# Perceiver block on 8 cores: 400-key chunks for the first context, a 128-row third term, the query path moved, score tiles in pairs

## The chip, the cores and the metric

The kernel runs on the 8 cores of one Trainium2 chip. Every core runs the same program on its own two of the 16 batch entries (the last, grouped stage gives each core its own pair of weight matrices); nothing is exchanged. The metric is the device time of the slowest core in microseconds.

## The reference

x is (16, 64, 256), the context (16, 1601, 192); all is float32.

```python
x = x + xattn(layernorm(x), ctx)   # q = x@q_w+q_b; k, v = split(ctx@kv_w+kv_b); 16 heads of 16; softmax over 1601 keys; @proj_w+proj_b
x = x + attn(layernorm(x))         # causal self-attention over 64 rows, rotary, RMS-normed q and k, 16 heads; @W_proj.T
x = x + ffn(layernorm(x))          # per group of 128 rows: (x@W1[g].T+b1[g])@W2[g].T+b2[g]
```

## The kernel before

**Split products.** Keys and values need near-float32 precision from bfloat16 matmuls. Each operand is held as a high half and a low half (value minus high half). The 192 context columns are 128 main rows and 64 rest rows. In HBM the rest rows lie twice, in partitions 0 to 63 and 64 to 127; on the chip `ctx_hl` holds three planes for each context b: 0 the main rows' high half, 1 the rest rows (partitions 0 to 63 the high half, 64 to 127 the low half), 2 the main rows' low half. A product is five matmuls into one PSUM bank (`TERMS`, L618); the third, `wkv_lo` times the rest rows' high half, runs over 64 rows.

**Units.** A k unit is one chunk of keys (512, 512, 512, 65) for one half g of the 256 key columns: five matmuls (L632), then ScalarE writes `k_hi` with the bias (L466), then VectorE `k_lo` (L928), which frees the bank. A v unit is two tiles of 128 keys, ten matmuls of 256 columns (L643); ScalarE copies it to `v_ones` (L454). k and v units take the four banks K0 to K3 in turn (`KV_ORDER`). SP copies k_hi and k_lo by DMA (`stack_k`, L327; twelve DMAs for each half of a context's keys, three for each j of four, a j being two of the eight head pairs) into `k_stack`, 96 rows high, plus two rows of ones that GpSimd sets (L401). An a unit is the scores of one head pair over half of the keys (L659); VectorE takes their maximum (L952). From the maxima come two more rows of `q_stack` (transposes L668, copy L495), and then a b tile gives shifted scores with keys on the partitions (L678), ScalarE takes exp into `probs` (L505, two buffers), and a pv tile adds up probs times values (L695, sixteen heads, columns of 32). a and b work takes banks S0 to S2 in turn.

**Order.** Each engine's order is written out by hand, with waits on semaphores between engines. TensorE: `WARM` matmuls on zeros; the k units of context 0, with the transposes of the normed x (L726) behind the first two; the query product (L771); `KV_FIRST`, with `q_select` (L707) behind its first unit; `PHASE_X`: the a units of context 0, each with the next of the list `_kv` behind it; the value bias row (L783) and the `MAX_FILL` units; `PHASE_YZ`: stage Y, b tile, a unit(s) of context 1 and pv tile of context 0 for each of 13 tiles, and stage Z, b(1, t+2) then pv(1, t); then the tail (output projection, self-attention, feed-forward), in which matmuls on the feed-forward weights (L741) fill gaps.

SP issues all DMAs in one order: key weights, context 0 in three loads, small arrays, x, constants, value weights between them, query weights, context 1 in three loads (each waits until context 0's part of `ctx_f` has been read), then the stacks and the later weights. ScalarE converts context 0 (L454), VectorE subtracts for plane 2 (L919), GpSimd for the lower part of plane 1 (L368); GpSimd splits all of context 1 alone (L376, L379, L368).

```python
KV_FIRST = [("v", 0, 0), ("v", 0, 1), ("k", 1, 0), ("k", 1, 1), ("v", 0, 2), ("v", 0, 3), ("v", 0, 4)]
TERMS = [(wkv_hi, 0, 0, P), (wkv_lo, 0, 0, P), (wkv_lo, 1, 1, 64), (wkv_hi, 0, 2, P), (wkv_hi, 1, 1, P)]
```

Of the kernel before, what the change touches and what calls it, by code (L numbers as in the profile page):

```python
# [1241 lines left out]
```

## Time and profile before

| what | value |
|---|---|
| median of 3 runs | 124.33 us (124.04 to 125.39) |
| the profiled execution | 125.49 us |
| span of its slowest core | 123.4 us |
| busy in the span: PE, DVE, ACT, POOL | 114.0, 80.2, 63.8, 43.9 us |
| DMA | 13.64 MB, 41.7% of 16 engines' span |

PE is TensorE, PEld its weight loads (a row of its own, as they overlap matmuls), DVE VectorE, ACT ScalarE, POOL GpSimd, SP the engine that issues the DMAs. The median and the profiled execution differ, so a sum made on the trace is carried over to the median by that difference. L632 is line 632 of the kernel.

### The profile page before, as it was taken

Reading aid. Unit: us, or ns where it says so; the run is one execution under the profiler, and the core shown is the slowest. Engines: PE = TensorE matmul, PEld = TensorE weight load, DVE = VectorE, ACT = ScalarE, POOL = GpSimd, SP = SyncE. Lnnn points to the kernel's source line nnn. Section 1 sums busy time; section 2 is a strip of 40 time slices with the busy share of each in tenths; the row PEclk is TensorE's granted clock in tenths of the full one; section 3 lists DMA queues with packets and bytes.
Section 4 is the critical chain, followed back from the end, with each engine's and each line's share of the span. In section 5 each row is a group of like instructions: output and inputs, shape, how many; then the busy total and the mean of one; then the engine's idle time right before and its main releaser. Section 6 shows DMA issues by size and latency. Waiting matters only on the chain.

```text
span 123.4 us, 3625 instructions; the slowest of 8 cores (120.1 to 123.4 us)
## 1 busy us (share of the span) xinstructions
PE 114.0 (92%) x1575; PEld 70.6 (57%) x1578; DVE 80.2 (65%) x131; ACT 63.8 (52%) x97; POOL 43.9 (36%) x40
## 2 busy tenths in 40 slices
PE   6957499999999999999999999899999999999990
PEld 2311123644544435555566767688887698777870
DVE  0223997754067988878877778079993649684641
ACT  4234637574434333134856756988899312576210
POOL 1015999999999900002439600000000007100010
PEclk9999859999999999999999999999999999985999
DMA  2999667886854899999910000000000000000001
GB/s 86 167 273 303 242 169 179 213 183 138 243 121 94 218 356 282 224 239 323 237 40 5 8 0 5 5 0 5 5 5 5 0 0 0 0 5 0 0 0 43
DMA packets 7503, 13.64 MB, mean 111 GB/s; under 512 B 1216, under 2 KB 3136, under 8 KB 7232
## 3 DMA queue, kind: packets, MB, share of 16 engines
q1 hardware_dynamic: 7488, 13.42, 41.7%
q8 instruction: 12, 0.20, 0.7%
q14 instruction: 3, 0.02, 0.1%
HBM read 8.37 MB, written 0.13 MB: 69 GB/s over the span
## 4 chain that ended last, share of the span: by engine, by line
PE 67%; issue 13%; DMA 6%; DVE 5%; ACT 3%; SPq 2%; POOL 1%; POOLq 1%; DVEq 0%; ACTq 0%
PE o_ps L695 12%; PE s_ps L678 10%; PE s_ps L643 10%; PE s_ps L659 9%; DMA ctx_f<-ctx 6%; PE m_ps L632 5%; PE o_ps L643 5%; PE s_ps L632 4%; PE o_ps L632 3%; ACT probs L505 3%; PE m_ps L643 1%; DVE xn L913 1%; PE m_ps L741 1%; ACT ctx_hl L454 1%; PE m_ps L668 1%
## 5 line engine op out<-in xcount | busy, mean ns | idle before, releaser
L952 DVE TENSOR_REDUCE max_part<-s_ps 128x1 f32<-128x1024 f32 (+1 forms) x32 | 30.6, 986 | 8.4 <-PE s_ps L659 8.4
L505 ACT ACTIVATE probs<-s_ps 128x1024 f32<-128x1024 f32 (+1 forms) x26 | 26.4, 1023 | 7.8 <-PE s_ps L678 6.5
L362 POOL TENSOR_TENSOR rstd<-rstd,mhalf 128x1 f32<-128x1 f32 x3 | 1.8, 595 | 47.1 <-DVE rstd L909 47.1
L695 PE MATMUL o_ps<-probs,v_ones 128*32 128x64 f32 (+1 forms) x832 | 17.0, 222 | 0.5 <-ACT probs L505 0.4
L695 PEld LDWEIGHTS o_ps<-probs,v_ones 128*32 128x32 f32 (+1 forms) x832 | 12.8, 109 | 5.8 <-issue 3.3
L678 PE MATMUL s_ps<-q_stack,k_flat 98*128 98x128 bf16 (+1 forms) x208 | 15.9, 220 | 0.2
L659 PE MATMUL s_ps<-k_flat,q_stack 96*128 96x512 bf16 x64 | 15.1, 334 | 0.2 <-ACT probs L505 0.2
L678 PEld LDWEIGHTS s_ps<-q_stack,k_flat 98*128 98x128 bf16 (+1 forms) x208 | 11.8, 99 | 2.9 <-ACT probs L505 0.6
L368 POOL TENSOR_TENSOR ctx_hl<-ctx_f,ctx_hl 64x512 bf16<-64x512 f32 (+1 forms) x6 | 8.1, 1345 | 9.2 <-ACT ctx_hl L454 8.9
L401 POOL MEMSET k_flat<- 2x6404 f32 x2 | 10.9, 5430 | 0.1
L454 ACT ACTIVATE v_ones<-s_ps 128x512 f32<-128x512 f32 x8 | 4.8, 600 | 8.8 <-PE s_ps L643 8.7
L643 PE MATMUL s_ps<-wkv_hi,ctx_hl 128*128 128x256 bf16 x48 | 9.2, 276 | 0.0
L643 PE MATMUL s_ps<-wkv_lo,ctx_hl 128*128 128x256 bf16 (+1 forms) x32 | 7.8, 276 | 0.0
L632 PE MATMUL s_ps<-ctx_hl,wkv_hi 128*128 128x512 bf16 (+1 forms) x19 | 5.6, 354 | 1.9 <-ACT ctx_hl L454 1.4
L759 PE MATMUL s_ps<-warm 128*128 128x512 bf16 x20 | 6.1, 477 | 1.2 <-DVE warm L981 1.2
L454 ACT ACTIVATE ctx_hl<-ctx_f 128x1024 bf16<-128x1024 f32 (+1 forms) x3 | 3.3, 1096 | 6.5 <-DMA ctx_f<-ctx 6.5
L659 PEld LDWEIGHTS s_ps<-k_flat,q_stack 96*128 96x128 bf16 x64 | 5.1, 98 | 2.5 <-ACT probs L505 0.4
L919 DVE TENSOR_TENSOR ctx_hl<-ctx_f,ctx_hl 128x512 bf16<-128x512 f32 (+1 forms) x3 | 3.2, 1076 | 5.0 <-ACT ctx_hl L454 5.0
L466 ACT ACTIVATE k_hi<-s_ps,small_sb 128x512 bf16<-128x512 f32 (+1 forms) x7 | 4.3, 632 | 3.0 <-PE s_ps L632 2.9
L423 POOL TENSOR_TENSOR xb<-x_sb,xb 128x256 f32<-128x256 f32 x1 | 0.7, 723 | 14.4 <-DVE xb L1011 14.4
L466 ACT ACTIVATE k_hi<-m_ps,small_sb 128x512 bf16<-128x512 f32 (+1 forms) x6 | 3.4, 564 | 4.3 <-PE m_ps L632 4.3
L928 DVE SCALAR_TENSOR_TENSOR k_lo<-s_ps,small_sb,k_hi 128x512 bf16<-128x512 f32 (+1 forms) x7 | 4.6, 677 | 1.4 <-ACT k_hi L466 1.4
(177 smaller groups left out, 197.7 us busy)
## 6 DMA issues: line engine op xcount, KB each, us to landing
ctx_f<-ctx SPq DMA_DIRECT2D x4, 512.0 KB, 6.0
k_flat<-k_hi SPq DMA_DIRECT2D x16, 128.0 KB, 4.7
ctx_f<-ctx SPq DMA_DIRECT2D x2, 577.0 KB, 7.6
k_flat<-k_hi SPq DMA_DIRECT2D x16, 72.1 KB, 3.1
k_flat<-k_lo SPq DMA_DIRECT2D x8, 128.0 KB, 4.1
ctx_f<-w SPq DMA_DIRECT2D x1, 1024.0 KB, 6.8
w2T_sb<-w2T SPq DMA_DIRECT2D x1, 1024.0 KB, 11.4
wkqv_sb<-wkqvT SPq DMA_DIRECT2D x1, 768.0 KB, 7.8
```

The source lines that it names most:

```text
L368: nc.gpsimd.tensor_tensor(ctx_hl[64:P, b, 1, k0:k1], ctx_f[64:P, 1, k0:k1], ctx_hl[64:P, b, 1, k0:k1], ALU.subtract).then_inc(rest_done[b], 1)
L401: nc.gpsimd.memset(k_flat[STACK:STACKM, b, :].bitcast(F32), BF16_ONES).then_inc(fills, 1)
L454: return nc.scalar.activation(dst, src, ACT.Copy)
L466: nc.scalar.activation(k_hi[:, b, g, at], slot(("k", b, u))[2][:, 0:keys], ACT.Identity, bias=k_bias[:, g:g + 1]).then_inc(khi_done, 1)
L505: nc.scalar.activation(probs[0:rows, i % 2, :], bank[0:rows, :], ACT.Exp).then_inc(free[name], 1)
L632: mm = pe.matmul(bank[:, 0:keys], w[0:rows, 0, wi, P * g:P * g + P], ctx_hl[0:rows, b, at, CHUNK * c:CHUNK * c + keys], start=(m == 0), st ...
L643: mm = pe.matmul(bank[0:keys, C * j:C * j + C], ctx_hl[0:rows, b, at, P * t:P * t + keys], w[0:rows, 1, wi, :], start=(m == 0), stop=(m == ...
L659: mm = pe.matmul(bank[:, at:at + w], lhs, k_stack[0:STACK, b, pair, HALF * half + at:HALF * half + at + w], start=True, stop=True)
L678: mm = pe.matmul(bank[0:keys, P * pair:P * pair + P], k_stack[:, b, pair, P * t:P * t + keys], q_stack[:, b, pair, :, :].rearrange("r h n ...
L695: mm = pe.matmul(o_ps[32 * j:32 * j + 32, N * g:N * g + N], v_ones[0:keys, b, t, VW * h:VW * h + 32], probs[0:keys, i % 2, N * h:N * h + N ...
L759: pe.matmul(s_ps[0][:, 0:CHUNK], warm[:, 0:P], warm[:, :], start=True, stop=True)
L952: V.tensor_reduce(max_part[:, pair, half:half + 1], bank[:, 0:HALF_KEYS[half]], AX.X, ALU.max).then_inc(free[name], 1)
```

## The change

Context 0 is loaded in four chunks (400, 400, 400, 401 keys), main rows and rest rows by separate DMAs, the rest rows once (64 partitions). GpSimd makes the rest rows' high half and the main rows' low half; VectorE makes the rest rows' low half, written to partitions 64 to 127; ScalarE makes the main rows' high half alone. Key units of context 0 run in pairs of one chunk, term by term, each term waiting only for its own plane. All chunks and score halves now cut at 400 and 800 keys. The third term runs over 128 rows, so it multiplies `wkv_lo` by the rest rows' low half too. `WARM` is 14, not 20. x's statistics, its transposes and the query product come behind the key units, with value units between; `KV_FIRST` is four v units, and all k units of context 1 stand in `PHASE_X`. The a units go j by j, and wait for the three stack DMAs of their j. Context 1's loads stand between the stack DMAs of context 0; w1 and w2T before context 1's second half of stacks, the other late weights behind it. Stage Z runs two b tiles, then two pv tiles, and `probs` has three buffers. GpSimd sets context 1's rows of ones after the value bias row. Some semaphores are joined.

```diff
-CHUNKS = -(-S // CHUNK)
-HALF = 2 * CHUNK
+BANK_COLS = 512
+CHUNK_AT = [(0, 400), (400, 800), (800, 1200), (1200, S)]
+CHUNKS = len(CHUNK_AT)
+HALF = 800
 VW = HD + 1
...
+PROBS = 3
...
-A_UNITS = [(half, pair) for half in range(2) for pair in range(PAIRS)]
+A_UNITS = [(half, 4 * g + j) for half in range(2) for j in range(PAIRS // 2) for g in range(2)]
...
-WARM = 20
+WARM = 14
...
+KV_FIRST = [("v", 0, u) for u in range(4)]
...
+_kv = [("v", 0, u) for u in range(4, 7)] + [("k", 1, u) for u in range(len(K_UNITS))] + [("v", 1, u) for u in V_UNITS]
+KV_PER_A = [1] * len(A_UNITS)
...
-for _t in range(KT):
-    if _t + 2 < KT:
-        PHASE_YZ.append(("b", 1, _t + 2))
+for _t in range(0, KT, 2):
+    PHASE_YZ += [("b", 1, _u) for _u in (_t + 2, _t + 3) if _u < KT]
     if _t == KT - 1:
         PHASE_YZ.append(("b12",))
-    PHASE_YZ.append(("pv", 1, _t))
+    PHASE_YZ += [("pv", 1, _u) for _u in (_t, _t + 1) if _u < KT]
...
+        def stack_ready(engine, b, half, j):
+            if half:
+                engine.wait_ge(stack_last_in[b][j], 16 * STACK_DMAS)
+            else:
+                engine.wait_ge(stack_first_in[j], 16 * STACK_DMAS * (b + 1))
...
-            def stack_k(b, units, k0, k1, there):
+            def load_ctx0(i):
+                k0, k1 = CHUNK_AT[i]
+                sp.dma_start(ctx_f[:, 0, k0:k1], ctx[0][:, 0, k0:k1]).then_inc(ctx_main_in[i], 16)
+                sp.dma_start(ctx_f[0:64, 1, k0:k1], ctx[0][0:64, 1, k0:k1]).then_inc(ctx_rest_in[i], 16)
+            def load_ctx1(i):
+                sp.wait_ge(lo_done[0], i + 1)
+                sp.wait_ge(rest_done[0], i + 1)
+                k0, k1 = CHUNK_AT[i]
+                sp.dma_start(ctx_f[:, :, k0:k1], ctx[1][:, :, k0:k1]).then_inc(ctx_main_in[i], 16)
...
+            def stack_k(b, half, j):
+                k0, k1 = (0, HALF) if half == 0 else (HALF, S)
+                for part, src in enumerate((k_hi, k_lo, k_hi)):
+                    both = k_stack[32 * part:32 * part + 32, b, :, k0:k1].rearrange("r (g a) s -> r g a s", g=2)
+                    sp.dma_start(both[:, :, j, :], src[32 * j:32 * j + 32, b, :, k0:k1]
+                                 ).then_inc(stack_last_in[b][j] if half else stack_first_in[j], 16)
...
             sp.dma_start(wkv_f[:, 0, :, :], wkv_k).then_inc(wkv_in[0], 16)
-            load_ctx(0, 0)
+            load_ctx0(0)
             sp.dma_start(small_sb[:, :], small).then_inc(small_in, 16)
+            for i in range(1, CHUNKS):
+                load_ctx0(i)
             sp.dma_start(x_sb[:, :], x).then_inc(x_in, 16)
-            load_ctx(0, 1)
             sp.dma_start(const_sb[:, :], consts).then_inc(const_in, 16)
             sp.dma_start(wkv_f[:, 1, :, :], wkv_v).then_inc(wkv_in[1], 16)
-            load_ctx(0, 2)
             sp.dma_start(wq_sb[:, :, :], wq).then_inc(wq_in, 16)
-            for i in range(len(CTX_AT)):
-                load_ctx(1, i)
-            stack_k(0, STACK_K[0], 0, HALF, stack_in[0][0])
+            keys_ready(0, STACK_K[0])
+            stack_k(0, 0, 0)
+            load_ctx1(0)
+            stack_k(0, 0, 1)
+            load_ctx1(1)
+            stack_k(0, 0, 2)
+            load_ctx1(2)
+            stack_k(0, 0, 3)
+            load_ctx1(3)
+            keys_ready(0, STACK_K[1])
+            for j in range(PAIRS // 2):
+                stack_k(0, 1, j)
             sp.dma_start(wp_sb[:, :, :], wp).then_inc(wp_in, 16)
             sp.dma_start(rows_sb[:, :], rows).then_inc(rows_in, 16)
-            stack_k(0, STACK_K[1], HALF, S, stack_in[0][1])
-            sp.wait_ge(lo_done[1], len(CTX_AT))
-            sp.wait_ge(rest_done[1], len(CTX_AT))
+            keys_ready(1, STACK_K[0])
+            for j in range(PAIRS // 2):
+                stack_k(1, 0, j)
+            sp.wait_ge(lo_done[1], CHUNKS)
+            sp.wait_ge(rest_done[1], CHUNKS)
             sp.dma_start(w1_sb, w1).then_inc(w12_in, 16)
             sp.dma_start(w2T_sb, w2T).then_inc(w12_in, 16)
-            stack_k(1, STACK_K[0], 0, HALF, stack_in[1][0])
+            keys_ready(1, STACK_K[1])
+            for j in range(PAIRS // 2):
+                stack_k(1, 1, j)
             sp.dma_start(wkqv_sb[:, :, :], wkqvT).then_inc(wkqv_in, 16)
             sp.dma_start(wprojT_sb[:, :, :], wprojT).then_inc(wprojT_in, 16)
             sp.dma_start(wproj_sb[:, :, :], wproj).then_inc(wproj_in, 16)
-            stack_k(1, STACK_K[1], HALF, S, stack_in[1][1])
             sp.wait_ge(done["y_out"], 1)
             sp.dma_start(out, y_out[:, :]).then_inc(out_sent, 16)
...
+            def rest_high(i):
+                k0, k1 = CHUNK_AT[i]
+                pool.wait_ge(ctx_rest_in[i], 16)
+                nc.gpsimd.tensor_scalar(ctx_hl[0:64, 0, 1, k0:k1], ctx_f[0:64, 1, k0:k1], 1.0, 0.0, ALU.mult, ALU.add
+                                        ).then_inc(rest_hi_done, 1)
+            def low(i):
+                k0, k1 = CHUNK_AT[i]
+                pool.wait_ge(hi_done[0], i + 1)
+                nc.gpsimd.tensor_tensor(ctx_hl[:, 0, 2, k0:k1], ctx_f[:, 0, k0:k1], ctx_hl[:, 0, 0, k0:k1],
+                                        ALU.subtract).then_inc(lo_done[0], 1)
...
-                k0, k1 = CTX_AT[i]
-                pool.wait_ge(ctx_in[i], 32)
+                k0, k1 = CHUNK_AT[i]
+                pool.wait_ge(ctx_main_in[i], 32)
+                if i:
+                    pool.wait_ge(rest_done[1], i)
...
+                nc.gpsimd.tensor_tensor(ctx_hl[64:P, 1, 1, k0:k1], ctx_f[64:P, 1, k0:k1], ctx_hl[64:P, 1, 1, k0:k1],
+                                        ALU.subtract).then_inc(rest_done[1], 1)
 
...
-            pool.wait_ge(fills, 1)
-            rest(0, 0)
-            root(0)
-            pool.wait_ge(done["rstd0"], 1)
-            rest(0, 1)
             nc.gpsimd.memset(heads[:, :, :, HD], 1.0).then_inc(fills, 1)
             nc.gpsimd.memset(v_ones[:, :, :, H * VW:VROW], 0.0).then_inc(fills, 1)
             nc.gpsimd.memset(max_hl[:, :, :], 0.0).then_inc(fills, 1)
-            pool.wait_ge(fills, 4)
-            rest(0, 2)
-            split(0)
-            split(1)
-            split(2)
-            for b in range(2):
-                nc.gpsimd.memset(k_flat[STACK:STACKM, b, :].bitcast(F32), BF16_ONES).then_inc(fills, 1)
-                pool.wait_ge(fills, 5 + b)
-            nc.gpsimd.memset(v_diag[:, :, :], 0.0).then_inc(fills, 1)
-            nc.gpsimd.memset(k_wide[:, :], 0.0).then_inc(fills, 1)
+            for i in range(CHUNKS):
+                rest_high(i)
+                low(i)
+            root(0)
             nc.gpsimd.memset(ones[:, :], 1.0).then_inc(fills, 1)
...
+            for i in range(CHUNKS):
+                split(i)
+            pool.wait_ge(rest_done[1], CHUNKS)
+            nc.gpsimd.memset(k_flat[STACK:STACKM, 0, :].bitcast(F32), BF16_ONES).then_inc(fills, 1)
+            pool.wait_ge(fills, FILLS)
             pool.wait_ge(small_in, 16)
...
+            pool.wait_ge(done["vb_rows"], 2)
+            nc.gpsimd.memset(k_flat[STACK:STACKM, 1, :].bitcast(F32), BF16_ONES).then_inc(fills, 1)
+            pool.wait_ge(fills, FILLS + 1)
+            nc.gpsimd.memset(v_diag[:, :, :], 0.0).then_inc(fills, 1)
+            nc.gpsimd.memset(k_wide[:, :], 0.0).then_inc(fills, 1)
...
-                copy(ctx_hl[:, 0, 0:2, k0:k1], ctx_f[:, :, k0:k1]).then_inc(hi_done[0], 1)
+                k0, k1 = CHUNK_AT[i]
+                act.wait_ge(ctx_main_in[i], 16)
+                copy(ctx_hl[:, 0, 0, k0:k1], ctx_f[:, 0, k0:k1]).then_inc(hi_done[0], 1)
...
+                if i >= PROBS:
+                    act.wait_ge(pv_done, i - PROBS + 1)
+                nc.scalar.activation(probs[0:rows, i % PROBS, :], bank[0:rows, :], ACT.Exp).then_inc(free[name], 1)
...
             hi(1)
+            hi(2)
             act.wait_ge(small_in, 16)
             k_unit(0, 0)
             k_unit(0, 1)
-            hi(2)
+            hi(3)
             k_unit(0, 2)
-            act.wait_ge(done["xT0_ps"], 1)
-            copy(xT[:, :, :], two(s_ps[1])).then_inc(done["xT0"], 1)
             k_unit(0, 3)
             wkv_high(1)
             for u in range(4, len(K_UNITS)):
                 k_unit(0, u)
+            act.wait_ge(fills, 3)
+            v_unit(0, 0)
+            act.wait_ge(done["xT0_ps"], 1)
+            copy(xT[:, :, :], two(s_ps[1])).then_inc(done["xT0"], 1)
+            v_unit(0, 1)
+            q_high()
+            v_unit(0, 2)
             act.wait_ge(const_in, 16)
-            act.wait_ge(fills, 3)
-            q_high()
...
+            MAIN_TERMS = [(wkv_hi, 0, 0), (wkv_lo, 0, 0)]
+            REST_TERMS = [(wkv_lo, 1, 1), (wkv_hi, 1, 1)]
+            LOW_TERMS = [(wkv_hi, 0, 2)]
+            TERMS = MAIN_TERMS + REST_TERMS + LOW_TERMS
+            def k_terms(b, u, bank, terms, start=False, stop=False):
+                c, g = K_UNITS[u]
+                k0, k1 = CHUNK_AT[c]
+                for m, (w, wi, at) in enumerate(terms):
+                    mm = pe.matmul(bank[:, 0:k1 - k0], w[:, 0, wi, P * g:P * g + P], ctx_hl[:, b, at, k0:k1],
+                                   start=start and m == 0, stop=stop and m == len(terms) - 1)
+                return mm
...
+            def k_pair(c):
+                u = 2 * c
+                pe.wait_ge(hi_done[0], c + 1)
+                banks = [wait_free(("k", 0, u + g)) for g in range(2)]
+                for g in range(2):
+                    k_terms(0, u + g, banks[g], MAIN_TERMS[:1], start=True)
+                if c == 0:
+                    pe.wait_ge(wkv_lo_done, 1)
+                for g in range(2):
+                    k_terms(0, u + g, banks[g], MAIN_TERMS[1:])
+                pe.wait_ge(rest_done[0], c + 1)
+                for g in range(2):
+                    k_terms(0, u + g, banks[g], REST_TERMS)
+                pe.wait_ge(lo_done[0], c + 1)
+                for g in range(2):
+                    k_terms(0, u + g, banks[g], LOW_TERMS, stop=True).then_inc(k_done, 1)
...
-                mm.then_inc(k_done, 1)
+                c, _ = K_UNITS[u]
+                pe.wait_ge(hi_done[b], c + 1)
+                pe.wait_ge(rest_done[b], c + 1)
+                pe.wait_ge(lo_done[b], c + 1)
+                k_terms(b, u, wait_free(("k", b, u)), TERMS, start=True, stop=True).then_inc(k_done, 1)
...
-                if pair == 0:
-                    pe.wait_ge(stack_in[b][half], 16 * STACK_DMAS)
+                if pair < PAIRS // 2:
+                    stack_ready(pe, b, half, pair)
...
                     pe.wait_ge(max_rows, b + 1)
+                    pe.wait_ge(fills, FILLS + b)
...
             pe.wait_ge(wkv_hi_done, 1)
-            k_unit(0, 0)
-            k_unit(0, 1)
+            for c in range(CHUNKS):
+                k_pair(c)
+            pe.wait_ge(wkv_hi_done, 2)
+            pe.wait_ge(wkv_lo_done, 2)
+            run(KV_FIRST[0])
             pe.wait_ge(const_in, 16)
             turn2(s_ps[1], xn, "xn0", "xT0_ps")
-            for u in range(2, len(K_UNITS)):
-                k_unit(0, u)
+            run(KV_FIRST[1])
...
+            run(KV_FIRST[2])
             q_select()
-            for what in KV_FIRST[1:] + PHASE_X:
+            for what in KV_FIRST[3:] + PHASE_X:
                 run(what)
...
+            def rest_low(i):
+                k0, k1 = CHUNK_AT[i]
+                dve.wait_ge(rest_hi_done, i + 1)
+                V.tensor_tensor(ctx_hl[64:P, 0, 1, k0:k1], ctx_f[0:64, 1, k0:k1], ctx_hl[0:64, 0, 1, k0:k1],
+                                ALU.subtract).then_inc(rest_done[0], 1)
...
             wkv_low(0)
-            lo(0)
-            dve.wait_ge(x_in, 16)
-            norm(0, x_sb[:, :], None)
-            lo(1)
-            normed(0, x_sb[:, :])
+            rest_low(0)
+            rest_low(1)
+            rest_low(2)
             dve.wait_ge(small_in, 16)
             k_unit(0, 0)
             k_unit(0, 1)
+            rest_low(3)
+            dve.wait_ge(x_in, 16)
+            norm(0, x_sb[:, :], None)
+            k_unit(0, 2)
+            k_unit(0, 3)
+            wkv_low(1)
+            normed(0, x_sb[:, :])
+            for u in range(4, len(K_UNITS)):
+                k_unit(0, u)
             dve.wait_ge(const_in, 16)
             V.tensor_copy(identb[:, :], ident).then_inc(done["identb"], 1)
             V.tensor_copy(causal_b[:, :], causal).then_inc(done["causal_b"], 1)
-            lo(2)
-            k_unit(0, 2)
-            k_unit(0, 3)
-            wkv_low(1)
-            for u in range(4, len(K_UNITS)):
-                k_unit(0, u)
```

## Rows read from the trace of the kernel before

**Rows 1.** Cores: span and mean granted TensorE clock.
```profile
core 0: 120.6 us, clock 1.000
...
core 4: 123.4 us, clock 0.972
```

**Rows 2.** Windows, core 4: busy us and count by engine, granted clock, DMA.
```profile
10.00:15.00 5.00, 2.71 (x11) 0.88 (x11) 3.29 (x6) 2.92 (x4) 3.70 (x6) 0.98 0.88 281
15.00:20.00 5.00, 5.00 (x15) 1.31 (x14) 3.99 (x7) 2.81 (x6) 4.67 (x5) 0.68 0.60 142
```

**Rows 3.** Chain of waits, in time: start us, us, what.
```profile
13.96 0.41 PE s_ps L726 x2
...
33.67 0.43 PE s_ps L659 x2
34.11 1.29 PE m_ps L632 x5
...
52.92 1.51 PE m_ps L643 x10
...
54.94 0.51 PE s_ps L783 x2
...
59.12 0.55 PE s_ps L678 x8
...
80.78 1.00 PE s_ps L678 x16
...
82.36 0.55 PE s_ps L678 x8
82.92 0.58 PE o_ps L695 x32
...
95.67 0.76 PE m_ps L741 x6
```

**Rows 4.** Weight loads by shape: busy us, mean ns, idle time before them.
```profile
L643 PEld LDWEIGHTS s_ps<-wkv_lo,ctx_hl 128*128 128x128 bf16 x16 | 1.6, 98 | 0.6
...
L643 PEld LDWEIGHTS s_ps<-wkv_lo,ctx_hl 64*128 64x128 bf16 x16 | 1.5, 93 | 3.4 <-issue 3.4
```

**Rows 5.** Timeline of ScalarE, first context load used.
```profile
7.48 1.06 ACT L454 ACTIVATE ctx_hl<-ctx_f 128x1024 bf16<-128x1024 f32 x1 [2.96 <-DMA ctx_f<-ctx]
```

**Rows 6.** All that touches tile ctx_f: ns min/median/max, starts.
```profile
L368 POOL TENSOR_TENSOR ctx_hl<-ctx_f,ctx_hl x6: 1155/1284/1597, 8.7 to 27.6; 64x512 bf16<-64x512 f32 x4, 64x577 bf16<-64x577 f32 x2
...
L919 DVE TENSOR_TENSOR ctx_hl<-ctx_f,ctx_hl x3: 692/693/1843, 8.6 to 15.7; 128x512 bf16<-128x512 f32 x2, 128x577 bf16<-128x577 f32 x1
L376 POOL TENSOR_SCALAR ctx_hl<-ctx_f x3: 1162/1368/1435, 17.1 to 25.0; 128x1024 bf16<-128x1024 f32 x2, 128x1154 bf16<-128x1154 f32 x1
L379 POOL TENSOR_TENSOR ctx_hl<-ctx_f,ctx_hl x3: 1174/1176/1287, 18.6 to 26.3; 128x512 bf16<-128x512 f32 x2, 128x577 bf16<-128x577 f32 x1
...
DMA to landing us min/median/max: 5.1/6.3/9.5
```

**Rows 7.** ScalarE's groups by shape.
```profile
L466 ACT ACTIVATE k_hi<-s_ps,small_sb 128x512 bf16<-128x512 f32 x6 | 4.0, 685 | 3.0 <-PE s_ps L632 2.9
```

**Rows 8.** VectorE's groups by shape.
```profile
L952 DVE TENSOR_REDUCE max_part<-s_ps 128x1 f32<-128x1024 f32 x16 | 19.2, 1219 | 5.2 <-PE s_ps L659 5.2
L952 DVE TENSOR_REDUCE max_part<-s_ps 128x1 f32<-128x577 f32 x16 | 11.5, 753 | 3.2 <-PE s_ps L659 3.2
L928 DVE SCALAR_TENSOR_TENSOR k_lo<-s_ps,small_sb,k_hi 128x512 bf16<-128x512 f32 x6 | 4.3, 743 | 1.4 <-ACT k_hi L466 1.4
```

**Rows 9.** The stack DMAs on SP's queue: ns min/median/max; us to landing.
```profile
L327 SPq DMA_DIRECT2D k_flat<-k_hi x32: 586/597/2109, 20.1 to 60.4; - x32
...
DMA to landing us min/median/max: 2.1/3.5/8.1
```

**Rows 10.** Timeline of ScalarE, last stage of scores.
```profile
81.37 13.53 ACT L505 ACTIVATE probs<-s_ps 128x1024 f32<-128x1024 f32 x12 [0.39 <-PE s_ps L678]
```

**Rows 11.** Timeline of VectorE ahead of the tail.
```profile
91.20 2.29 DVE L1035 TENSOR_TENSOR w2T_sb<-ctx_f,w2T_sb 128x2048 bf16<-128x2048 f32 x1
```

More of the change, by code:

```diff
@@ L149, in build @@
         mhalf = sb("mhalf", [P, 1])
-        warm = sb("warm", [P, CHUNK], BF16)
+        warm = sb("warm", [P, BANK_COLS], BF16)
         rope_w = sb("rope_w", [P, 2, 2, HD])
@@ L264, in build @@
             sem(n) for n in ("wp_in", "wkqv_in", "wprojT_in", "wproj_in", "w12_in"))
-        ctx_in = [sem(f"ctx_in{c}") for c in range(3)]
-        stack_in = [[sem(f"stack_in{b}{half}") for half in range(2)] for b in range(2)]
+        ctx_main_in = [sem(f"ctx_main_in{c}") for c in range(CHUNKS)]
+        ctx_rest_in = [sem(f"ctx_rest_in{c}") for c in range(CHUNKS)]
+        stack_first_in = [sem(f"stack_first_in{j}") for j in range(PAIRS // 2)]
+        stack_last_in = [[sem(f"stack_last_in{b}{j}") for j in range(PAIRS // 2)] for b in range(2)]
         out_sent = sem("out_sent")
@@ L323, in stack_k @@
                     sp.wait_ge(free[name], n + 1)
-                for j in range(PAIRS // 2):
-                    for part, src in enumerate((k_hi, k_lo, k_hi)):
-                        both = k_stack[32 * part:32 * part + 32, b, :, k0:k1].rearrange("r (g a) s -> r g a s", g=2)
-                        sp.dma_start(both[:, :, j, :], src[32 * j:32 * j + 32, b, :, k0:k1]).then_inc(there, 16)
+            def stack_k(b, half, j):
[4 more added lines that the diff above has]
+                                 ).then_inc(stack_last_in[b][j] if half else stack_first_in[j], 16)
@@ L430, in _ @@
             pool.wait_ge(w12_in, 32)
-            for half in range(2):
-                pool.wait_ge(stack_in[1][half], 16 * STACK_DMAS)
+            for j in range(PAIRS // 2):
+                stack_ready(pool, 1, 0, j)
+                stack_ready(pool, 1, 1, j)
             nc.gpsimd.tensor_scalar(w2_hl[:, 0, :, :], w2T_sb, 1.0, 0.0, ALU.mult, ALU.add).then_inc(done["w2_hl"], 1)
@@ L527, in _ @@
                 k_unit(0, u)
+            act.wait_ge(fills, 3)
[5 more added lines that the diff above has]
+            v_unit(0, 2)
             act.wait_ge(const_in, 16)
-            act.wait_ge(fills, 3)
-            q_high()
-            for what in KV_FIRST + PHASE_X + MAX_FILL[:1]:
+            q_stacked()
+            for what in KV_FIRST[3:] + PHASE_X + MAX_FILL[:1]:
                 if what[0] == "k":
@@ L535, in _ @@
                     v_unit(*what[1:])
-                if what == KV_FIRST[0]:
-                    q_stacked()
             max_row(0)
@@ L641, in v_unit @@
                     keys = tile_keys(t)
-                    for m, (w, wi, at, rows) in enumerate(TERMS):
-                        mm = pe.matmul(bank[0:keys, C * j:C * j + C], ctx_hl[0:rows, b, at, P * t:P * t + keys],
-                                       w[0:rows, 1, wi, :], start=(m == 0), stop=(m == len(TERMS) - 1))
+                    for m, (w, wi, at) in enumerate(TERMS):
+                        mm = pe.matmul(bank[0:keys, C * j:C * j + C], ctx_hl[:, b, at, P * t:P * t + keys],
+                                       w[:, 1, wi, :], start=(m == 0), stop=(m == len(TERMS) - 1))
                 mm.then_inc(v_done, 1)
@@ L656, in a_unit @@
                 lhs = q_stack[0:STACK, b, pair, :, :].rearrange("r h n -> r (h n)")
-                for at in range(0, HALF_KEYS[half], CHUNK):
-                    w = min(CHUNK, HALF_KEYS[half] - at)
+                for at in range(0, HALF_KEYS[half], BANK_COLS):
+                    w = min(BANK_COLS, HALF_KEYS[half] - at)
                     mm = pe.matmul(bank[:, at:at + w], lhs,
```

112 lines of the change are left out of this document (30 added, 82 removed).

## The prediction

> **What bounds the kernel now.** I first read the spans and clocks of the cores: the profiled core is the slowest, at a mean granted clock of 0.972, and a core at 1.000 is 2.8 us shorter [rows 1]. Its windows show TensorE busy 2.71 of 5 us at 10 to 15 us, and 5.00 of 5 afterwards, at a granted clock of 0.68 in the first such window (that is, partly at 1.2 GHz instead of 2.4) and 1.00 after it [rows 2]. The chain of waits says the rest: from 13.96 us on nearly every piece is TensorE work, laid end to end through the key, value and score units [rows 3]. So two things can shorten this kernel: a start that feeds TensorE earlier, and less TensorE time in the units behind it. The profiled execution took 125.49 us, its span 123.4, so 2.1 us lie around the span; the median of the runs shown is 1.16 us below that execution.
>
> **A hidden cost in the five-term units.** A value unit of two tiles is ten matmuls of 256 columns in 1.51 us; a key unit is five of 512 columns in 1.29 us [rows 3]. At 2.4 GHz the columns alone take 10 x 107 ns = 1.07 us and 5 x 213 ns = 1.07 us. Both have 0.22 us too much per group of five. The weight-load groups place it: the sixteen loads over 64 rows have 3.4 us of idle time before them, 0.21 us each, while the equally many 128-row loads of the same tensor have 0.6 us together [rows 4]. So TensorE runs dry once per group, ahead of the 64-row third term. With the third term over 128 rows I take a tile at 5 x 107 = 0.535 us, a two-tile unit at 1.07 us, and a 400-key unit at 5 x 167 = 0.835 us. Bounds: the whole 0.22 us goes, or none of it does. The Trainium skill speaks on both sides here. TensorEngine Tiling (Array Packing), section Key Properties, says that a change of tiling mode drains TensorE, and the rows agree with it. TensorE: Matmul & The Clock Gate, in its rules for kernel authors, says that a matmul over few rows takes the same time as one over 128; taken alone that would leave each unit as it is, which is the second rival below.
>
> **Step 1, the start: a(0,0) from 33.5 to about 23.4 us.** Today a 512-key chunk waits for both row groups: ScalarE converts it at 7.48 us [rows 5], and TensorE stands or goes slowly until the transpose of x at 13.96 [rows 3]. The new first load is 200 KB and not 512; I estimate it usable at 5.4 us (no earlier than 4.5, no later than 7.5). WARM 14 ends the warm matmuls near 5.9 us, so nothing is queued in front. Then GpSimd has two operations per chunk. From its rows: converting 1024 columns takes 1.37 us (median), so 400 take 0.55; a 128x512 subtraction takes 1.18, so 128x400 takes 0.92 [rows 6]. I take 1.1 for the latter, as subtractions on VectorE and GpSimd at once stretch: of VectorE's three the 128x577 one took 1.84 us and the 128x512 ones 0.69, and GpSimd's over 64 rows range from 1.16 to 1.60 [rows 6]. With 0.1 us of handovers that is 1.75 us per chunk, four chunks from 6.0: 13.0 us. In the Trainium skill, SBUF — State Buffer, section Who interferes with whom, the two engines lock one port pair against each other for a whole instruction; the 1.84 us above is what that looks like here.
>
> GpSimd is not the last to let go, though. Eight key units use four banks, so pair 2 waits until VectorE has read pair 0. ScalarE reads a 400-key unit in about 0.6 us (0.69 for 512 [rows 7]) and VectorE in 0.63 (0.743 for 512, less 112 columns at 1.04 ns, the slope between its maxima over 1024 and 577 [rows 8]). VectorE's order is three subtractions (the third about 10.5 us), units 0 and 1 (11.7), the fourth subtraction (12.4), the statistics (13.2), units 2 and 3 (14.5). So pair 2 runs 11.7 to 13.4, pair 3 from 14.5 to 16.2 (ten matmuls of 167 ns are 1.67 us). Then v00 (17.3), transpose (17.7), v01 (18.8), the query product of 1.0 (19.8), v02 (20.9), selection 0.6 behind the query's low part (21.7), v03 (22.8); the query stack on VectorE and ScalarE takes 1.7 from 21.7, so a(0,0) comes at 23.4. Moving the query path behind the key units costs two exposed waits of some 0.3 and 0.6 us, both in these numbers. Gain 10.1 us; bounds 6 (a chunk at 2.6 us on GpSimd, and a slow clock) and 12.5 (banks never waited for, all units behind GpSimd's 13.0).
>
> **Step 2, the feed of the score units.** Each stack DMA costs the SP queue 0.60 us, and about 0.63 with the gap behind it [rows 9]. Context 1's loads now stand behind the stacks of context 0, which wait for VectorE's unit 3 (14.5 us). Three DMAs make one j, so j = 0 is issued by 16.5 and lands 3.5 us later (median [rows 9]) to 5, by 21.5, before 23.4; today all twelve must land before the first score unit. Each further j with its context load is 2.6 us of SP; the score units ask for one j in 2.8 to 3.0 us. Context 1's last chunk is issued at 24.9 and lands 6.3 us later (median [rows 6]) at 31; GpSimd then needs 3.0 us a chunk (800 columns converted, two subtractions) and ends at 34 to 35.4, and TensorE asks for the last at 35.3. Slack of 0 to 2 us all along, at no cost in the sum; price without it in the first rival.
>
> **Step 3, the score stretch of context 0.** Today 21.27 us, from 33.67 to 54.94 [rows 3]. New: sixteen score units, three value units (five tiles), eight key units, five value units (ten tiles). A score unit over 800 keys is 0.34 us of TensorE; its maximum on VectorE is 0.98 (1.219 for 1024, 0.753 for 577 [rows 8]), overlapping to 0.94. In the value part TensorE bounds: 1.41 us a step. In the key part VectorE bounds: 0.94 + 0.57 = 1.51 a step against 0.34 + 0.835 = 1.18. Sum: 3.7 + 8 x 1.51 + 5 x 1.41, less about 1 us of lead that the two score banks give = 21.8. So +0.5, although TensorE's own work would be 20.2 us: here most of what is saved by the third term turns into waiting for VectorE. Three units more stand in this stretch than today, and three fewer (four, not seven) ahead of it in step 1.
>
> **Step 4, up to b(0,0).** Today 54.94 to 59.12, 4.18 us [rows 3]. New: 0.51 + 1.07 + 0.34 + 0.45 (turn), then ScalarE's row copy 1.02 and handovers: 3.5. Gain 0.7. The rows of ones in k_flat (one memset for context 0) and vb_rows are done by about 42.7 on GpSimd, needed at 45.
>
> **Step 5, stage Y.** 13 tiles at the same work; two score units in one step now cost VectorE 1.88 us against 1.81 on TensorE: +0.2.
>
> **Step 6, the pairs of tiles.** One tile is 1.14 us of TensorE (0.55 + 0.58); two score tiles in a row took 1.00 [rows 3], 0.10 less. Twelve exps in a row took 13.53 us [rows 10] at TensorE's pace; ScalarE alone needs 1.02 plus about 0.05 each. TensorE falls to about 1.08 a tile, ScalarE stands at 1.07: both bind, gain 0.8 us, between 0.3 and 1.2. The third probs buffer only makes this possible. The tail from 95.67 on [rows 3] is unchanged; VectorE's split of w1 ends at 93.49 [rows 11], 2 us ahead of it, which covers the 0.8. The joined semaphores of the norms cost nothing.
>
> **Sum.** -10.1 + 0.5 - 0.7 + 0.2 - 0.8 = -10.9 on the profiled execution: 114.6. Its start ran at the low clock and my timeline has none; TensorE is still half idle there, so I add 1.0: 115.6. Less the 1.16 us to the median: **114.4 us**.
>
> **Rivals.**
> - *The feed sets the pace.* If transfers land as the slowest did, 8.1 us after issue [rows 9], step 2's slack is overdrawn by 3 us on the stacks or by as much on context 1's chunks: 117.4. For it: over 17 us, 4.1 MB must move. Against: one j now suffices.
> - *The dry spots stay* (they belong to the switch of weights, not to the row count). Eight tiles ahead of the score stretch 1.8, eleven to fifteen in it about 3.0, three behind it 0.7: 5.5 more, 119.9. Against: the 128-row loads of the same tensor have none [rows 4].
> - *Slower: the low clock.* TensorE idles in the start and is busy 78% of the key part of step 3 (1.18 of 1.51). Before the low-clock window now stands the idle one [rows 2]. If the clock stayed at 1.2 GHz from the start through step 3, its 27 us of work there would take 27 more: about 140 at worst. From about 20 us at the low level on (10 lost) the gain is gone. Against: today the low clock cost 1.6 us once (0.32 of a 5 us window [rows 2]), and TensorE has no long pause afterwards.
> - *The start runs ideally*, bounded by GpSimd alone, and VectorE lags less: 111.
>
> **How the numbers follow.** Forecast, 111.5 to 116.5: 0.62. Late feed, to 119: 0.18. Dry spots stay: 0.07. Under 111.5: 0.07. Low clock or another stall that costs more than 10 us: 0.04; what is left, 0.02, lies near no change. The range 111 to 119 leaves out less than 2 in 10. About 1% is what a measurement can tell from no change. Faster 0.94, same 0.02, slower 0.04.
>
> **What would show it.** Two-tile value units of 1.07 us and no idle time before the third term's loads (right), or 1.5 (wrong). a(0,0) near 23.4, with waits for VectorE's reads of pairs 0 and 1 ahead of it. In the key part TensorE waiting for max_part; in the value part not. Waits for a DMA ahead of score units, or for context 1's split, would show the first rival; windows at clock 0.5 behind 20 us the third. Exps spaced at 1.05 to 1.08 us in stage Z.

## The result, and the profile after

The changed kernel took 123.37 us (median of 21 runs, 122.02 to 125.29); the kernel before, 125.15 us over its 21 runs beside them. The ratio is 0.9868 (95% interval 0.9830 to 0.9905): 1.3% faster, where 8% was forecast, and outside the range of 111 to 119 us. The profiled execution took 123.38 us, its span 121.6, so 1.8 us lie around it.

First the cores (span, mean granted clock of TensorE), which answer to [rows 1]. The profiled core is again the slowest, and the fastest is again one near 1.000. The cores now lie between 115.1 and 121.6 us, before between 120.1 and 123.4: the mean fell more than the slowest, which sets the time.

```profile
core 3: 116.6 us, clock 0.985
core 4: 121.6 us, clock 0.958
...
core 7: 115.1 us, clock 0.998
```

The chain of waits of core 4 answers to [rows 3] (start us, us, what). "issue" is time in which the engine waited for nothing that the profile shows.

```profile
8.63 1.44 DVE ctx_hl L971
10.07 1.75 issue
11.82 1.31 DVE ctx_hl L971
13.17 1.19 DVE k_lo L979 x2
14.50 3.49 PE s_ps L659 x10
...
28.13 0.50 PE s_ps L710 x2
28.62 1.09 PE s_ps L694 x10
...
33.91 0.64 DVE k_lo L979
34.55 0.90 DVE max_part L1003
...
50.14 0.43 PE s_ps L835 x2
...
53.56 0.64 PE s_ps L730 x8
...
60.49 3.14 issue
...
64.83 0.67 PE s_ps L710 x2
65.49 1.01 PE o_ps L747 x32
...
91.95 1.02 PE o_ps L747 x63
92.97 1.09 issue
```

A value unit of two tiles is now 1.09 us and not 1.51: the dry spots ahead of the third term are gone. The three "issue" pieces and the 3.49 us for ten matmuls that should take 1.67 are where the gain went. The first piece is no pause: the 1.44 us from 8.63 on and the 1.75 behind them are one VectorE subtraction, of 3.27 us. Core 4's windows, in the columns of [rows 2], show what stood beside them.

```profile
10.00:15.00 5.00, 1.70 (x8) 0.79 (x9) 4.91 (x6) 2.05 (x5) 2.70 (x3) 0.85 0.47 128
15.00:20.00 5.00, 5.00 (x16) 2.23 (x15) 3.93 (x9) 1.09 (x2) 0.71 (x2) 0.50 0.24 54
...
55.00:60.00 5.00, 4.70 (x128) 3.28 (x128) 3.54 (x4) 3.26 (x5) 0.00 (x0) 1.00 1.00 281
60.00:65.00 5.00, 1.86 (x43) 1.20 (x42) 0.99 (x1) 1.11 (x2) 0.00 (x0) 0.97 1.07 263
65.00:70.00 5.00, 5.00 (x96) 3.18 (x98) 2.33 (x3) 2.60 (x3) 2.98 (x2) 0.69 0.38 148
```

At 15 to 20 us the granted clock is 0.50 throughout, the 1.2 GHz level, after a window in which TensorE was busy 1.70 of 5 us (2.71 before the change, [rows 2]). At 60 to 65 us TensorE is busy 1.86 of 5 us while the DMA engines are full (1.07), and the next window is partly at the low clock (0.69). The timeline of TensorE places that second gap in the middle of one tile's 32 matmuls, where no wait stands:

```profile
60.19 0.30 PE L747 MATMUL o_ps<-probs,v_ones 128*32 128x64 f32 x5
63.64 0.64 PE L747 MATMUL o_ps<-probs,v_ones 128*32 128x64 f32 x27 [3.14 <-issue]
```

The balance by the prediction's steps, core 4, in us (b12, line 768, stands ahead of the last pv tile). The last column is the mean change of all eight cores:

| stretch | before | after | change | forecast | mean change |
|---|---|---|---|---|---|
| start to a(0,0) | 33.5 | 28.1 | -5.4 | -10.1 | -6.8 |
| score stretch, to line 835 | 21.3 | 22.0 | +0.7 | +0.5 | +0.7 |
| line 835 to b(0,0) | 4.2 | 3.4 | -0.8 | -0.7 | +0.2 |
| b(0,0) to b12 (stages Y and Z) | 35.3 | 40.7 | +5.4 | -0.6 | +3.1 |
| b12 to the end | 29.0 | 27.3 | -1.7 | 0 | -0.4 |
| span | 123.4 | 121.6 | -1.8 | | -3.1 |

The 1.7 us at the end are no effect of an edit: core 4 of the kernel before had a granted clock of 0.66 at 110 to 115 us, and 1.00 there now. The stretch b(0,0) to b12 took the same 35.3 us on all cores before, and 35.5 to 40.8 us after. The miss on the profiled execution, 7.8 us (123.4 against 115.6), is then: start 4.7, less the 1.0 I had allowed for the clock; stages Y and Z 6.0; the score stretch and step 4 together 0.1; the end -1.7; around the span -0.3.

### The profile page after: what moved, and what is told of

Read it like the earlier page. It is cut to its first block, busy times and chain, and to the rows that moved or that the text cites. A ratio compares the mean times of both kernels' runs of the same rounds, so it can differ in the third digit from the quotient of the medians.

```text
span 121.6 us, 3647 instructions; the slowest of 8 cores (115.1 to 121.6 us)
## 1 busy us (share of the span) xinstructions
PE 106.4 (88%) x1572; PEld 74.4 (61%) x1572; DVE 81.1 (67%) x132; ACT 61.6 (51%) x98; POOL 45.1 (37%) x48
## 4 chain that ended last, share of the span: by engine, by line
PE 51%; DVE 19%; issue 17%; DMA 4%; ACT 4%; SPq 2%; POOL 1%; POOLq 1%; DVEq 0%
PE o_ps L747 11%; PE s_ps L730 9%; DVE max_part L1003 8%; PE s_ps L710 7%; PE s_ps L694 6%; DMA ctx_f<-ctx 4%; DVE k_lo L979 3%; PE s_ps L659 3%; DVE ctx_hl L971 2%; PE o_ps L659 2%; PE m_ps L659 2%; PE m_ps L694 2%; ACT probs L534 2%; DVE q_stack L994 1%; PE o_ps L694 1%
## 5 line engine op out<-in xcount | busy, mean ns | idle before, releaser
L1003 DVE TENSOR_REDUCE max_part<-s_ps 128x1 f32<-128x800 f32 (+1 forms) x32 | 30.9, 989 | 12.2 <-PE s_ps L710 12.2
L534 ACT ACTIVATE probs<-s_ps 128x1024 f32<-128x1024 f32 (+1 forms) x26 | 25.6, 1028 | 12.2 <-PE s_ps L730 12.0
L710 PE MATMUL s_ps<-k_flat,q_stack 96*128 96x512 bf16 x64 | 16.6, 346 | 1.5 <-DVE q_stack L994 0.6
L659 PE MATMUL s_ps<-ctx_hl,wkv_hi 128*128 128x400 bf16 (+1 forms) x24 | 7.4, 382 | 1.3 <-DVE k_lo L979 1.3
L971 DVE TENSOR_TENSOR ctx_hl<-ctx_f,ctx_hl 64x400 bf16<-64x400 f32 (+1 forms) x4 | 6.4, 1615 | 2.5 <-POOL ctx_hl L389 2.4
L495 ACT ACTIVATE k_hi<-s_ps,small_sb 128x400 bf16<-128x400 f32 (+1 forms) x8 | 4.6, 594 | 5.9 <-PE s_ps L659 5.9
L456 POOL TENSOR_TENSOR ctx_hl<-wkqv_sb 128x512 f32<-128x512 f32 x1 | 1.3, 1262 | 14.9 <-DMA wkqv_sb<-wkqvT 14.9
L405 POOL TENSOR_SCALAR ctx_hl<-ctx_f 128x800 bf16<-128x800 f32 (+1 forms) x4 | 3.4, 861 | 8.1 <-DMA ctx_f<-ctx 7.8
L495 ACT ACTIVATE k_hi<-o_ps,small_sb 128x400 bf16<-128x400 f32 (+1 forms) x4 | 2.4, 598 | 6.2 <-PE o_ps L659 6.2
L694 PE MATMUL s_ps<-wkv_lo,ctx_hl 128*128 128x256 bf16 x28 | 5.3, 272 | 0.0
L979 DVE SCALAR_TENSOR_TENSOR k_lo<-s_ps,small_sb,k_hi 128x400 bf16<-128x400 f32 (+1 forms) x8 | 4.9, 632 | 0.5 <-ACT k_hi L495 0.5
```

Source lines behind the costliest of these rows:

```text
L495: nc.scalar.activation(k_hi[:, b, g, k0:k1], slot(("k", b, u))[2][:, 0:k1 - k0], ACT.Identity, bias=k_bias[:, g:g + 1]).then_inc(khi_done, 1)
L534: nc.scalar.activation(probs[0:rows, i % PROBS, :], bank[0:rows, :], ACT.Exp).then_inc(free[name], 1)
L659: mm = pe.matmul(bank[:, 0:k1 - k0], w[:, 0, wi, P * g:P * g + P], ctx_hl[:, b, at, k0:k1], start=start and m == 0, stop=stop and m == len ...
L694: mm = pe.matmul(bank[0:keys, C * j:C * j + C], ctx_hl[:, b, at, P * t:P * t + keys], w[:, 1, wi, :], start=(m == 0), stop=(m == len(TERMS ...
L710: mm = pe.matmul(bank[:, at:at + w], lhs, k_stack[0:STACK, b, pair, HALF * half + at:HALF * half + at + w], start=True, stop=True)
L971: V.tensor_tensor(ctx_hl[64:P, 0, 1, k0:k1], ctx_f[0:64, 1, k0:k1], ctx_hl[0:64, 0, 1, k0:k1], ALU.subtract).then_inc(rest_done[0], 1)
```

## The experiments

Four kernels ran, on one chip with shared runs of the kernel before (median 125.59 us). The ratios below are against it. Four more were planned and not run; what they would have told is named at the end of this section. Two theories stood against each other for stages Y and Z. The theory of late instructions: TensorE stands because its own instructions, which also come by DMA, are late behind data. Its rival: the stall belongs to a place in the program, whatever the DMA engines do.

**1. The changed kernel, with its five late weight loads held back until five tiles of stage Y are done.**

```diff
-            sp.dma_start(w1_sb, w1).then_inc(w12_in, 16)
-            sp.dma_start(w2T_sb, w2T).then_inc(w12_in, 16)
...
+            sp.wait_ge(pv_done, 5)
+            sp.dma_start(w1_sb, w1).then_inc(w12_in, 16)
+            sp.dma_start(w2T_sb, w2T).then_inc(w12_in, 16)
```

> The changed kernel, with the five late weight loads (w1, w2T, wkqvT, wprojT, wproj, 3.3 MB) issued only once the fifth pv tile is done, about 64 us. Theory A (TensorE's instructions arrive through the same 16 DMA engines, and stage Y asks for them while data keeps these busy): the idle stretch of 0.5 to 3.1 us inside a pv tile near 60 us and the one at the maxima's transposes near 49 us shrink to under 0.5 us, from the first b tile to the bias sum (L768 in the changed kernel) takes 36 us or less on every core instead of 35.5 to 40.7, and the kernel is 2 to 3.5 us faster than the changed one, near 120.5. Theory B (the stall belongs to the place in the code, whatever the DMA engines do): it stays at 2 to 3 us at the same pv tile, and the time stays at 123.4.

Measured: 123.53 us, ratio 0.9803 (0.9723 to 0.9884), not told apart from the changed kernel's 0.9868. No core stands at 60 us any more; they stand at 68 to 76 us, for 0.6 to 2.4 us, where the loads now run. From b(0,0) to b12 the mean of the cores is 38.2 us, against 38.5: the stall moved and was not removed. One core had neither a late start nor a low clock, and it comes near the forecast: core 2, span 113.2 us, clock 1.000, 36.4 us from b(0,0) to b12. Its chain, with one end-of-stage stall left:

```profile
49.43 0.63 PE s_ps L731 x8
...
83.96 1.02 PE o_ps L748 x63
84.98 0.68 issue
```

Core 1 of the same run shows the other outcome. It stands 1.06 and 2.4 us between 68 and 76 us, and its window behind that is at the low clock (0.55):

```profile
65.00:70.00 5.00, 3.94 (x103) 2.71 (x93) 4.10 (x7) 2.05 (x2) 0.00 (x0) 1.00 0.99 254
...
75.00:80.00 5.00, 4.42 (x84) 4.05 (x87) 3.21 (x4) 1.94 (x2) 4.78 (x2) 0.55 0.01 3
```

**2. The kernel before, with the same five loads held back until two score tiles of stage Y are done.** That kernel had no such stall.

```diff
+            stack_k(1, STACK_K[0], 0, HALF, stack_in[1][0])
+            stack_k(1, STACK_K[1], HALF, S, stack_in[1][1])
+            sp.wait_ge(b_done, 2)
...
-            stack_k(1, STACK_K[0], 0, HALF, stack_in[1][0])
...
-            stack_k(1, STACK_K[1], HALF, S, stack_in[1][1])
```

> The kernel before, with the same five weight loads held until its second b tile is done (about 60.5 us), so that 3.3 MB keep the DMA engines busy from 61 to about 73 us, in its stage Y, which has no stall today. Theory A: stalls of 1 to 3 us appear inside TensorE's sequences of stage Y, and the kernel is 1.5 to 4 us slower than before. Theory B (place in the code): no stall, time as before within 1 us, as nothing needs these weights before 80 us.

Measured: 130.95 us, ratio 1.0401 (1.0320 to 1.0483), slower. From b(0,0) to b12 the mean is 40.2 us, against 35.3. Every core now has stalls inside its tiles. Here core 6, timeline and then window:

```profile
67.53 0.31 PE L696 MATMUL o_ps<-probs,v_ones 128*32 128x64 f32 x7
70.26 0.58 PE L696 MATMUL o_ps<-probs,v_ones 128*32 128x64 f32 x25 [2.42 <-issue]
```
```profile
65.00:70.00 5.00, 2.84 (x63) 1.73 (x59) 3.16 (x3) 2.12 (x3) 0.00 (x0) 1.00 1.01 308
```

None of the change's edits is in this kernel, so none of them is needed for the stall: DMA traffic beside the dense tiles is enough. That settles against the rival.

**What the DMA records say of both.** The table of queues of the changed kernel has two queues of instructions beside the one of data:

```profile
q1 hardware_dynamic: 7840, 13.01, 41.8%
q8 instruction: 12, 0.20, 0.6%
```

Its 12 packets are 16 KB each. I read their start times out of the trace's DMA records and numbered TensorE's matmuls in order, from 0. On all eight cores of the changed kernel the gap at 58 to 64 us, where there is one, ends at matmul 455, and the one at the end of stage Z at matmul 1347. In experiment 1 the long ones end at 709 and 836 (at 836 the changed kernel stands 0.42 us too, waiting for `probs`), in experiment 2 nearly all at 463 and 590 (460 and 587 where three records are missing). These numbers lie 127 to 128 apart or a multiple of it: one packet is some 128 matmuls of a dense stage with their weight loads. And each stall ends 2.2 to 3.0 us after a packet began. The times from the packet to the matmul that ends at each step, core 4:

```
us from the packet's start to the matmul      455   583   711   839   967  1095  1223  1347
after  (stalls at 455 and 1347)              2.87  3.27  4.80  4.00  3.58  2.82  2.52  2.30
                                              463   590   718   846   974  1102  1230  1358
before (no stall)                            3.49  4.36  4.85  0.25  0.11  3.63  3.14  3.36
```

A value near 0 means that the packet for the next block had already begun when this block was taken up; there is no shortage there. TensorE runs dry when it asks for a block sooner than 2.2 to 3.0 us after its packet began, and full DMA engines hardly change that time (2.3 to 2.9 us at the stalls beside idle ones). What they change is when the packet begins: on core 4 TensorE took up the block ahead of matmul 455 at 55.8 us, and the next packet began at 60.77, 4.9 us later, with the DMA share at 1.00; in the kernel before it began 1.2 us after the same point (61.46 and 62.70). In stage Z, with the DMA engines idle, these delays are 0.2 to 1.3 us, and the packets of the changed kernel on core 4 began 3.8 to 3.9 us apart (at 84.0, 87.9, 91.8). Its blocks hold less time than that: 3.00 us from 967 to 1095, 3.62 to 1223, and 2.54 us of work up to 1347, as only 8 of these 124 matmuls are score matmuls and the others are pv. The lead shrinks from 3.58 to 2.30 and the stall of 1.09 us follows. The old order needed 3.52, 3.52 and 3.97 us for the same blocks and kept 3 us of lead to the end. That the block is what TensorE waited for is read from these times and numbers, with two experiments that moved the stalls; no run changed the instruction stream alone.

In the Trainium skill, Runtime: NRT & Kernel Launch, section Instruction fetch mechanics, says that an engine's sequencer has a DMA queue of its own and fetches the next block of instructions while it works through the present one, and that crossing a block's edge is mostly hidden. The mechanism agrees with these records. "Mostly hidden" does not hold at each edge here: 0.4 to 3.3 us stand open at one to three of them on nearly every core.

**3. The changed kernel, with GpSimd waiting for VectorE's subtraction of the rest rows before it starts its own of the same chunk.**

```diff
+                pool.wait_ge(rest_done[0], i + 1)
```

> The changed kernel; GpSimd waits for VectorE's subtraction of a chunk's rest rows before its own subtraction of that chunk (one wait more). Theory C (VectorE's subtractions of 0.57 us stretch to 1.3 and up to 3.3 us because GpSimd's run at the same time, and this is what delays the key units on the slow cores): each takes at most 0.7 us, the first score unit comes at 23 to 25 us on every core that keeps its full clock (24.0 to 28.1 today), the kernel is 1 to 2.5 us faster. Rival D (the low clock in the start is the whole loss, and comes whatever VectorE does): subtractions are short, but the first score unit still comes at 26 to 28 us on half of the cores and the time does not move by more than 1 us. If GpSimd's longer order of about 2.1 us a chunk became the bound, the last key unit would end near 16.5 us all the same.

Measured: 123.56 us, ratio 0.9813 (0.9750 to 0.9877), again not told apart from the change. Its profiled execution took 124.63 us, more than its median, so I take from it durations and the starts below, and no span. The subtraction of 64x400 (ns min/median/max, first and last start), first in the changed kernel on core 4:

```profile
L971 DVE TENSOR_TENSOR ctx_hl<-ctx_f,ctx_hl x4: 569/1309/3273, 6.3 to 14.4; 64x400 bf16<-64x400 f32 x3, 64x401 bf16<-64x401 f32 x1
```

and in this experiment on core 4, where it is as short on all eight cores:

```profile
L972 DVE TENSOR_TENSOR ctx_hl<-ctx_f,ctx_hl x4: 570/573/574, 6.6 to 13.2; 64x400 bf16<-64x400 f32 x3, 64x401 bf16<-64x401 f32 x1
```

So the operation costs 0.57 us, and 1.30 us when GpSimd's 0.94 us subtraction begins just ahead. When GpSimd starts one operation behind the other without a pause it is kept out of several in a row: 2.7 us on three cores, 3.3 and 4.1 on two more. a(0,0) comes at 24.9 to 26.5 us (24.0 to 28.1 without the wait), mean 25.6 against 26.0. The spread shrinks and the mean hardly moves, because the order itself costs time:

```profile
6.23 0.57 DVE L972 TENSOR_TENSOR ctx_hl<-ctx_f,ctx_hl 64x400 bf16<-64x400 f32 x1 [1.55 <-POOL ctx_hl L389]
8.43 0.57 DVE L972 TENSOR_TENSOR ctx_hl<-ctx_f,ctx_hl 64x400 bf16<-64x400 f32 x1 [1.62 <-POOL ctx_hl L389]
10.61 0.57 DVE L972 TENSOR_TENSOR ctx_hl<-ctx_f,ctx_hl 64x400 bf16<-64x400 f32 x1 [1.61 <-POOL ctx_hl L389]
```

That is 2.19 us a chunk (core 1). In the changed kernel, where GpSimd doesn't wait for VectorE, core 1 began them 1.72 us apart. Core 7 kept a granted clock of 1.00 from 10 to 20 us and still reached a(0,0) only at 25.4, so the clock is not what holds it there. The Trainium skill, SBUF — State Buffer, section Who interferes with whom, has the two engines exclude each other for a whole instruction; these rows agree, and the repeated loss is what the forecast left out.

**4. The kernel before, with only the third term widened to 128 rows.** It also multiplies the rest rows' low part by the low weights, which the kernel before leaves out, and so waits for the rest rows one term earlier.

```diff
-            TERMS = [(wkv_hi, 0, 0, P), (wkv_lo, 0, 0, P), (wkv_lo, 1, 1, 64), (wkv_hi, 0, 2, P), (wkv_hi, 1, 1, P)]
+            TERMS = [(wkv_hi, 0, 0, P), (wkv_lo, 0, 0, P), (wkv_lo, 1, 1, P), (wkv_hi, 0, 2, P), (wkv_hi, 1, 1, P)]
```

> The kernel before with the third term over 128 rows and nothing else (its wait for the rest rows stands one term earlier, as it reads their low half too). If the dry spots belong to the row count: two-tile value units of 1.09 us instead of 1.51, key units of 512 keys near 1.09 instead of 1.29, TensorE's work 8 us less of which the first stage and the waits for VectorE's maxima keep 3 to 4; time 4 to 5.5 us under before, unless stage Y comes early enough to meet the busy DMA engines, in which case an idle stretch of 1 to 3 us appears inside a pv tile and the gain is 2 to 3.5. If they belonged to the switch of weights: units and time as before.

Measured: 127.45 us, ratio 1.0137 (1.0087 to 1.0187): slower, although its units are as short as forecast. Chain of core 2, a key unit of five matmuls (1.29 in [rows 3]) and a value unit of ten (1.51):

```profile
30.69 1.08 PE m_ps L632 x5
...
32.21 1.09 PE s_ps L643 x10
```

What was saved turned into a wait for a transfer. TensorE is through with the units at 50 us and then lacks the stack of context 1, whose DMAs stand behind those of w1 and w2T. Core 3, timeline and then two windows:

```profile
58.44 1.04 PE L659 MATMUL s_ps<-k_flat,q_stack 96*128 96x512 bf16 x2 [7.79 <-DMA k_flat<-k_hi]
```
```profile
50.00:55.00 5.00, 0.65 (x6) 0.34 (x4) 1.14 (x5) 0.60 (x1) 0.72 (x1) 0.79 1.07 219
55.00:60.00 5.00, 1.56 (x9) 1.07 (x10) 0.48 (x1) 0.00 (x0) 0.00 (x0) 0.50 1.03 274
```

That wait is 0.8 to 7.8 us (mean 4.5) on the eight cores, and seven of them start the work behind it at the low clock, with 1.0 us for two matmuls that take 0.6 on core 2. Core 2, with the 0.8 us wait, has a span of 116.4 us, 4.2 below its own before; the slowest core sets the time and has 125.3.

**Not run.** Four things stay open. Whether matmuls of no use in the two waits of the start would keep the clock at its upper level. Whether the weights in 13 pieces, one released per tile, leave room for the instruction packets. What the third term is worth inside the changed kernel. Whether the three together reach the forecast. No version that beats the changed kernel measurably was found.

## Why the prediction was wrong, point by point

- *A hidden cost in the five-term units*: right. Value units 1.07 forecast, 1.09 measured; a 400-key unit 0.835 forecast, 0.86 to 0.89 measured in the score stretch. Experiment 4 shows it for this edit alone. The second rival, dry spots that stay, is out.
- *Step 1, the start*: wrong, in the term for VectorE's subtractions. I took about 0.6 us each on VectorE and stretched GpSimd's (1.1 us; it took 0.94). VectorE is the one that loses: 1.30 us at best beside GpSimd, up to 4.1. On cores 1 and 7, with nothing above 1.31, pair 2 came at 12.4 (forecast 11.7) and a(0,0) at 24.0 and 24.2 (23.4), so the rest of that timeline was right. On core 4 pair 2 came at 14.50, 2.8 us late, and the granted clock of 0.50 made it last 3.49 us and not 1.67. Experiment 3 shows the lock, and also that to yield isn't free. The clock was priced at 1.0 us in the sum; pair 2 lost 1.8 us to it, and pair 3 behind it, 2.92 us for 1.67, another 1.25. The bounds of this step (6 to 12.5 us gained) hold the mean of the cores, 6.8, and not core 4's 5.4.
- *Step 2, the feed*: right; in the profiled core no score unit of context 0 or 1 waits for a DMA.
- *Step 3*: 22.0 us against 21.8. VectorE paces the key part as forecast, 0.90 + 0.54 us a step in the chain, a little under the 1.51 I took.
- *Step 4*: 3.4 against 3.5 on core 4, but 4.3 to 6.4 on cores 1, 3, 5 and 7, so that the mean of the cores lost 0.2 us where 0.7 were to be gained. On these four TensorE stands 0.6 to 1.9 us ahead of matmul 289, the first transpose of the maxima, which is at no block's edge. VectorE's cast in front of it, 0.19 us in the kernel before, lasts 1.9 to 3.2 us there and ends 0.05 us behind GpSimd's memset of context 1's rows of ones. The change moved that memset here, and step 4 counts context 0's alone. No run moved the memset away, so this cause is read from the trace alone. Core 1, whose granted clock at 50 to 55 us is 0.66:

```profile
44.56 5.43 POOL L439 MEMSET k_flat<- 2x6404 f32 x1
46.84 3.19 DVE L1017 CAST max_hl<-neg_max 128x8 bf16<-128x8 f32 x1
50.37 0.93 PE L719 MATMUL m_ps<-identb,max_hl 128*98 128x128 bf16 x8 [1.91 <-issue]
```

- *Step 5, stage Y*: wrong, and the largest miss: +0.2 was forecast. I took "13 tiles at the same work" and so the same time. The tiles start 5.5 us earlier now on core 4, into transfers that had ended before the old ones needed new instructions: the DMA share at 60 to 65 us is 1.07 now, and was 0.44 in the kernel before (the line below, core 4). A block of instructions comes late, TensorE stands 1.0 to 3.1 us on seven of eight cores, and on four of them (0, 2, 4, 6) the granted clock at 64 to 68 us is 0.59 to 0.89. On core 4 that is 3.14 us of standing and about 1.5 us of low clock (2.65 us for the three pieces from 65.49, which take 1.47 otherwise).

```profile
60.00:65.00 5.00, 4.77 (x127) 3.09 (x126) 4.10 (x4) 3.53 (x4) 1.82 (x2) 1.00 0.44 97
```

- *Step 6, the pairs*: right in size, by two errors that cancel. Twelve exps took 11.64 us against 13.53 [rows 10], 1.9 less and not 0.8, as a tile costs 1.015 us of TensorE and not 1.08. But at that pace TensorE outruns its instructions, and 1.09 us go at the end of stage Z (0.4 to 1.1 on seven cores).
- *The rivals*: none of them was this case. The low clock was meant as one long stretch worth over 10 us; on core 4 it came as two short ones, which cost 3.1 us (pairs 2 and 3) and 1.5 us, each behind a pause with another cause. The chance left for a stall of another kind was 0.04, far too little for a change that moves the densest stage onto other transfers.

## What to carry to other kernels

When an edit lets a dense stage start earlier, lay its new window over the DMA share of the old profile; TensorE's own instructions come through the same DMA engines, and a stage of short matmuls (128 in 2.5 to 3.7 us in stage Z) has little lead. Where VectorE and GpSimd run side by side, look for who begins first, how soon it begins again and how long it takes: the loser can lose several rounds, and here even a cast of 8 columns lasted to the end of a memset. Price a pause of TensorE at more than its length, since here the low clock doubled what stood behind it.

## What the runs showed of the hardware that was not expected

- TensorE's instructions arrive as packets of 16 KB, each usable 2.2 to 3.0 us after its start. They ran short even with the DMA engines idle (share 0.01 at 85 to 95 us on core 4), where blocks held 3.00, 3.62 and 2.54 us of work; at 3.52, 3.52 and 3.97 they didn't.
- Beside full DMA engines (share 0.9 and more) a packet began up to 5.9 us after TensorE had taken up the block ahead (experiment 2, core 5; 1.2 us on core 4 of the kernel before), which left TensorE standing for up to 3.3 us in the middle of a tile.
- VectorE's 64x400 subtraction, 0.57 us alone, took 1.30 us beside one GpSimd instruction and up to 4.1 us beside several in a row. Its cast of 128x8, 0.19 us alone, took 3.2 us beside a memset of 5.43.
- A third term over 64 rows cost 0.21 us more than one over 128, in units that otherwise had no idle time; yet taken out alone it made the kernel 1.4% slower.
